# Two-layer graph kernel: softmax steps and type one-hots of the first edge stage cut into parts, front work moved ahead of a wait, 150 instead of 154 edge columns scattered by GpSimd

**Trace summary.** How to read it: one execution, slowest core, us unless ns; L and a number is a source line. 1 busy time by engine, 2 the same in 40 slices (tenths; PEclk the granted TensorE clock), 3 DMA queues, 4 the chain that set the end, 5 groups by cost and what they waited for, 6 DMA issues and landing times.

```text
span 2916.1 us, 39808 instructions
## 1 busy us (share of the span) xinstructions
PE 2467.4 (85%) x9684; PEld 1618.8 (56%) x9684; DVE 1598.1 (55%) x4910; ACT 767.2 (26%) x2309; POOL 1583.7 (54%) x1662
## 2 busy tenths in 40 slices
PE   7999688678866998997889888888888884999994
PEld 3344355445535885444555555555555553888883
DVE  7755565767755424634666766567776665111113
ACT  3599322222313222210111111111111112332331
POOL 1377677777753541003777777577777771222220
PEclk9999899887877999998999989899999986999997
DMA  5311233334434776434555555433333443665565
GB/s 197 129 59 68 77 105 105 98 111 119 120 108 155 235 236 198 173 130 170 173 188 172 183 176 188 142 105 106 105 106 115 122 119 106 206 221 203 200 216 181
DMA packets 210658, 432.23 MB, mean 148 GB/s; under 512 B 39760, under 2 KB 129678, under 8 KB 201006
## 3 DMA queue, kind: packets, MB, share of 16 engines
q1 hardware_dynamic: 131528, 234.19, 23.4%
q0 software_dynamic: 75440, 192.81, 21.9%
q10 hardware_dynamic: 3510, 3.20, 0.3%
HBM read 326.29 MB, written 103.77 MB: 147 GB/s over the span
## 4 chain that ended last, share of the span: by engine, by line
PE 41%; DMA 11%; DVE 3%; issue 3%; POOL 2%; DVEq 1%; ACT 0%; SPq 0%; POOLq 0%; ACTq 0%
DMA Gf<-hx_d,gid 9%; PE pb L692 9%; PE pb L982 7%; PE pb L423 7%; PE pb L969 7%; PE pb L725 6%; POOL Gf L626 2%; PE pb L751 1%; PE pb L757 1%; DVE xc L1098 1%; DMA hst<-y_d 1%; PE pb L809 1%; DVE oh L1068 1%; PE pb L764 0%; PE pb L955 0%
## 5 line engine op out<-in xcount | busy, mean ns | idle before, releaser
L626 POOL DMA_INDIRECT Gf<-hx_d,gid x1245 | 1198.3, 962 | 626.4 <-issue 428.8
L692 PE MATMUL pb<-Gf,oh 128*128 128x256 f32 (+1 forms) x2490 | 802.0, 433 | 245.4 <-DMA Gf<-hx_d,gid 177.1
L692 PEld LDWEIGHTS pb<-Gf,oh 128*128 128x128 f32 x2490 | 463.5, 208 | 528.5 <-issue 200.9
L1098 DVE TENSOR_TENSOR xc<-xc,pb 128x264 f32 (+1 forms) x830 | 348.9, 420 | 300.5 <-PE pb L692 273.2
L423 PE MATMUL pb<-wcat,xT 128*128 128x512 f32 x900 | 377.1, 573 | 3.2 <-ACT hst L464 3.1
L1068 DVE TENSOR_SCALAR oh<-iota,dstl,inv 128x128 f32<-128x128 f32 x830 | 297.1, 359 | 0.1
L1016 ACT ACTIVATE moe<-pb,parT 128x256 f32<-128x256 f32 (+1 forms) x384 | 170.3, 448 | 424.2 <-PE pb L969 418.8
L423 PEld LDWEIGHTS pb<-wcat,xT 128*128 128x128 f32 x900 | 168.7, 192 | 187.4 <-issue 185.0
L1098 DVE TENSOR_TENSOR accb<-accb,pb 128x256 f32 x415 | 172.9, 417 | 166.0 <-PE pb L692 155.6
L654 POOL DMA_INDIRECT y_d<-moe,desr x112 | 111.8, 998 | 264.7 <-DVE moe L1618 241.0
L648 POOL DMA_INDIRECT moe<-xn_d,tokr x112 | 110.0, 982 | 248.1 <-PE pb L957 149.4
(11 more groups left out here) (372 smaller groups left out, 3063.7 us busy)
## 6 DMA issues: line engine op xcount, KB each, us to landing
hx_d<-hst SPq DMA_DIRECT2D x74, 1024.0 KB, 4.2
tmpb<-in_L_ffn_W_dram SPq DMA_DIRECT2D x32, 1024.0 KB, 5.7
accb<-in_L_ffn_W_dram SPq DMA_DIRECT2D x32, 1024.0 KB, 5.8
Gf<-hx_d,gid POOLq DMA_INDIRECT x1245
tmpb<-in_L_ffn_W_dram SPq DMA_DIRECT2D x32, 512.0 KB, 4.1
accb<-in_L_ffn_W_dram SPq DMA_DIRECT2D x32, 512.0 KB, 4.5
moe<-dl_d SPq DMA_DIRECT2D x52, 256.0 KB, 3.7
b2c<-in_L_ffn_b_dram SPq DMA_DIRECT2D x64, 128.0 KB, 5.5
```

The source lines that it names most:

```text
L626: nc.gpsimd.indirect_dma_start(G[:, q, 0:D], None, hx2_d if n == 2 else hx_d, bass.IndirectOffsetOnAxis(gid[:, c:c + 1], axis=0)).then_inc ...
L692: nc.tensor.matmul(pb[bank[c % len(bank)]][:, 0:width], oh[:, k % OHN, :], G[:, q, 0:width], start=True, stop=True).then_inc(s_sg, 1)
L1098: v.tensor_tensor(at, at, pb[bank[c % len(bank)]][:, 0:width], ALU.add).then_inc(s_acc, 1)
```

**Timings so far.**

| | us |
|---|---|
| median of 3 runs | 2917.0 |
| time of the profiled execution | 2918.54 |
| its span | 2916.1 |
| DVE busy | 1598.1 (55%) |
| POOL busy | 1583.7 (54%) |
| PE busy | 2467.4 (85%) |
| last of the 154 scatters starts | 316.13 |
| first gather of the first edge stage starts | 325.75 |
| last gather of the first edge stage starts | 856.34 |
| first gather of the expert stage starts | 898.02 |

**Reference program.**

```python
# N = 3125 nodes of 256 floats, 50000 edges (src, dst sorted by dst), 8 edge types
edge_index = jnp.stack([src, dst])
xn = _layernorm(x)
x = x + _L0_gnn_ref(edge_index, xn, edge_type_8, ...) + _L0_mix_ref(xn[None], ...)[0]
x = x + _L0_ffn_ref(_layernorm(x)[None], ...)[0]          # top 2 of 8 experts
xn = _layernorm(x)
x = x + _L1_gnn_ref(edge_index, edge_type_8, xn, ...) + _L1_mix_ref(xn[None], ...)[0]
x = x + _L1_ffn_ref(_layernorm(x)[None], ...)[0]          # top 2 of 8 experts

# _L0_gnn_ref: one matrix per edge type, gather by source, sum by destination
hx = jnp.einsum('ni,rio->rno', x, weight)
msg = hx[edge_type, src]
agg = jax.ops.segment_sum(msg, dst, num_segments=num_nodes)
# ... + bias + x @ loop_weight, scaled

# _L0_mix_ref: linear attention, 4 heads of 32, 4 memory keys and values
q = jax.nn.softmax(q, axis=-2) * SCALE      # over the 32 features of a head
k = jax.nn.softmax(k, axis=-1)              # over all nodes and the memory keys
context = jnp.einsum('bhdn,bhen->bhde', k, v)
out = jnp.einsum('bhde,bhdn->bhen', context, q)
# ... @ w_out + b_out, RMS norm, + x
```

**Patch.** GpSimd scatters 150 columns instead of 154, so 241 are left to the one-hot products. The type one-hots, one VectorE operation of 128x3328 elements ahead of the first edge stage, become seven operations of at most 64 columns (128x512): the first stays where it was, the others stand in the stage at chunks 8, 16, ... 48, and ScalarE waits for the part that it needs. Seven small pieces of VectorE work, which stood behind that operation, move ahead of the wait for the placed and the scattered columns. In the attention's softmaxes each of six VectorE operations over 25 tiles becomes five over 5 tiles, one in each of five chunks in a row (the key maximum by a sixth operation over the five partial maxima); the chunk numbers of what hangs on them move forward.

```diff
-SCAT = 154
+SCAT = 150
+TG = 64

+        def type_columns(g):
+            cs = slice(TG * g, min(TG * (g + 1), COLS))
+            nc.vector.tensor_tensor(toh[:, cs], typ[:, cs].unsqueeze(2).to_broadcast([128, cs.stop - cs.start, R]),
+                                    iota[:, 0:R].unsqueeze(1).to_broadcast([128, cs.stop - cs.start, R]), ALU.is_equal)\
+                .then_inc(s_toh, 1)

 # VectorE, softmax steps by chunk
-                if c == 4:
+                if c == 1:
                     dve.wait_ge(s_qev, T)
                     ch(v.tensor_scalar(tmp[:, T - 1, 128:256], tmp[:, T - 1, 128:256], padneg, None, ALU.add))
-                    v.tensor_reduce(kmx, kv.rearrange("p t c -> p c t"), X, ALU.max).then_inc(s_v2p, 1)
-                if c == 10:
-                    ch(v.tensor_reduce(q4, qv, X, ALU.max))
-                if c == 15:
-                    v.tensor_tensor(qv, qv, q4b, ALU.subtract).then_inc(s_v2a, 1)
+                if 1 <= c < 1 + TI:
+                    ch.step(v.tensor_reduce(kpart[:, c - 1, :], kv[:, group(1), :].rearrange("p t c -> p c t"), X, ALU.max))
+                if c == 6:
+                    ch.wait()
+                    v.tensor_reduce(kmx, kpart.rearrange("p g c -> p c g"), X, ALU.max).then_inc(s_v2p, 1)
+                if 7 <= c < 7 + TI:
+                    ch.step(v.tensor_reduce(q4[:, group(7)], qv[:, group(7)], X, ALU.max))
...
+                if 13 <= c < 13 + TI:
+                    ch.wait()
+                    last = v.tensor_tensor(qv[:, group(13)], qv[:, group(13)], q4b[:, group(13)], ALU.subtract)
...
-                    v.tensor_tensor(kv, kv, pb[6][:, 0:128].unsqueeze(1).to_broadcast([P, T, 128]), ALU.subtract)\
-                        .then_inc(s_v2a, 1)
+                    last = v.tensor_tensor(kv[:, group(18)], kv[:, group(18)],
+                                           pb[6][:, 0:128].unsqueeze(1).to_broadcast([P, U, 128]), ALU.subtract)
...
-                    ch(v.tensor_reduce(q4, qv, X, ALU.add))
+                    ch.step(v.tensor_reduce(q4[:, group(27)], qv[:, group(27)], X, ALU.add))
...
-                if c == 41:
-                    v.tensor_tensor(qv, qv, q4b, ALU.mult).then_inc(s_v2a, 1)
+                if 33 <= c < 33 + TI:
+                    last = v.tensor_tensor(qv[:, group(33)], qv[:, group(33)], q4b[:, group(33)], ALU.mult)

 # VectorE, first edge stage
+                if n == 0 and c % BT == 0 and 0 < c // BT <= (COLS - 1) // TG:
+                    type_columns(c // BT)

 # ScalarE, first edge stage
-                act.wait_ge(s_toh, 1)
                 def types(c):
+                    if c % TG == 0:
+                        act.wait_ge(s_toh, c // TG + 1)

 # VectorE, end of the front
+            dve.wait_ge(s_par, 16 * 25)
+            dve.wait_ge(s_w0b, 16 * 2 * KC)
+            for k in range(KC):
+                last = v.tensor_scalar(wq0[:, k, :], wq0[:, k, :], gpre[:, k:k + 1], None, ALU.mult)
+                last.then_inc(s_vw, 1)
+            dve.wait_ge(s_sq, T)
+            rsq(r0, 1.0, 0.0, 1e-24, D ** 0.5)
+            dve.wait_ge(s_vw, KC)
+            dve.wait_ge(s_zr, 16)
+            ch(v.memset(cnt, 0.0))
+            v.memset(vv[:, :, 128:129], 1.0).then_inc(s_v2p, 1)
+            ch.step(v.tensor_tensor(gatb[:, 3, :], gatb[:, 0, :], gatb[:, 1, :], ALU.add))
+            ch.step(v.scalar_tensor_tensor(pay[:, :], pay[:, :], 0.0, pay[:, :], ALU.is_ge, ALU.add))
+            ch(v.tensor_scalar(bc[:, 2, :], bc[:, 2, :], D ** 0.5, None, ALU.mult))
             dve.wait_ge(s_sm, EC - SCAT)
             dve.wait_ge(s_recl, 16)
...
             dve.sem_inc(s_srt, 1)
-            v.tensor_tensor(toh, typ[:, :].unsqueeze(2).to_broadcast([128, COLS, R]),
-                            iota[:, 0:R].unsqueeze(1).to_broadcast([128, COLS, R]), ALU.is_equal).then_inc(s_toh, 1)
-            (the moved lines above, from the wait for s_par on)
+            type_columns(0)
             gather_dve(dve, 0, ch)
```

More of the change, by code:

```diff
@@ L841, in done @@
                     ins.then_inc(s_q, 1)
-                if c == 10:
+                if c == 8:
                     pe.wait_ge(s_v2p, 3)
@@ L846, in mixb @@
                     done(nc.tensor.transpose(pb[7][:, P:P + 4], memk[:, :], ident[0:4, 0:4]))
-                if c == 25:
+                if c == 14:
                     pe.wait_ge(s_v2p, 4)
                     done(nc.tensor.matmul(pb[6][:, 0:128], ones[:, :], dg, start=True, stop=True))
-                if 40 <= c < 45:
-                    if c == 40:
+                if 31 <= c < 36:
+                    if c == 31:
                         pe.wait_ge(s_a2v, 2)
-                    for t in range(U * (c - 40), U * (c - 39)):
+                    for t in range(U * (c - 31), U * (c - 30)):
                         nc.tensor.matmul(pb[7][:, 0:129], tmp[:, t, 128:256], vv[:, t, :], start=(t == 0), stop=False)
-                    if c == 44:
+                    if c == 35:
                         done(nc.tensor.matmul(pb[7][:, 0:129], memk[:, :], memv[:, :], start=False, stop=True))
-                if c == 49:
+                if c == 41:
                     pe.wait_ge(s_v2p, 5)
                     done(nc.tensor.transpose(pb[6][:, 0:128], ctxs, ident[:, :]))
-                if c == 52:
+                if c == 45:
                     pe.wait_ge(s_v2p, 6)
@@ L1184, in mixb, with group @@
             def mixb(c):
-                if c == 4:
+                def group(first):
+                    return slice(U * (c - first), U * (c - first + 1))
+                if c == 1:
                     dve.wait_ge(s_qev, T)
                     ch(v.tensor_scalar(tmp[:, T - 1, 128:256], tmp[:, T - 1, 128:256], padneg, None, ALU.add))
-                    v.tensor_reduce(kmx, kv.rearrange("p t c -> p c t"), X, ALU.max).then_inc(s_v2p, 1)
-                if c == 10:
-                    ch(v.tensor_reduce(q4, qv, X, ALU.max))
-                if c == 15:
-                    v.tensor_tensor(qv, qv, q4b, ALU.subtract).then_inc(s_v2a, 1)
-                if c == 20:
+                if 1 <= c < 1 + TI:
[5 more added lines that the diff above has]
+                    ch.step(v.tensor_reduce(q4[:, group(7)], qv[:, group(7)], X, ALU.max))
+                if c == 12:
                     dve.wait_ge(s_q, 2)
@@ L1197, in mixb @@
                     v.tensor_scalar(dg, ident[:, :], mcol, None, ALU.mult).then_inc(s_v2p, 1)
-                if c == 29:
-                    dve.wait_ge(s_q, 3)
-                    v.tensor_tensor(memk[:, :], memk[:, :], pb[6][0:4, 0:128], ALU.subtract)
-                    v.tensor_tensor(kv, kv, pb[6][:, 0:128].unsqueeze(1).to_broadcast([P, T, 128]), ALU.subtract)\
-                        .then_inc(s_v2a, 1)
-                if c == 35:
-                    dve.wait_ge(s_a2v, 1)
-                    ch(v.tensor_reduce(q4, qv, X, ALU.add))
-                    ch(v.reciprocal(qs, qs))
-                if c == 41:
-                    v.tensor_tensor(qv, qv, q4b, ALU.mult).then_inc(s_v2a, 1)
-                if c == 47:
+                if 13 <= c < 13 + TI:
+                    ch.wait()
+                    last = v.tensor_tensor(qv[:, group(13)], qv[:, group(13)], q4b[:, group(13)], ALU.subtract)
+                    if c == 12 + TI:
+                        last.then_inc(s_v2a, 1)
+                if 18 <= c < 18 + TI:
+                    if c == 18:
+                        dve.wait_ge(s_q, 3)
+                        v.tensor_tensor(memk[:, :], memk[:, :], pb[6][0:4, 0:128], ALU.subtract)
+                    last = v.tensor_tensor(kv[:, group(18)], kv[:, group(18)],
+                                           pb[6][:, 0:128].unsqueeze(1).to_broadcast([P, U, 128]), ALU.subtract)
+                    if c == 17 + TI:
+                        last.then_inc(s_v2a, 1)
+                if 27 <= c < 27 + TI:
+                    if c == 27:
+                        dve.wait_ge(s_a2v, 1)
+                    ch.step(v.tensor_reduce(q4[:, group(27)], qv[:, group(27)], X, ALU.add))
+                if c == 32:
+                    ch.wait()
+                    ch(v.reciprocal(qs, qs))
+                if 33 <= c < 33 + TI:
+                    last = v.tensor_tensor(qv[:, group(33)], qv[:, group(33)], q4b[:, group(33)], ALU.mult)
+                    if c == 32 + TI:
+                        last.then_inc(s_v2a, 1)
+                if c == 39:
                     dve.wait_ge(s_q, 4)
@@ L1212, in mixb @@
                     v.scalar_tensor_tensor(ctxs, pb[7][:, 0:128], rden, bmask[:, :], ALU.mult, ALU.mult).then_inc(s_v2p, 1)
-                if c == 51:
+                if c == 43:
                     dve.wait_ge(s_q, 5)
                     v.tensor_copy(ctxT, pb[6][:, 0:128]).then_inc(s_v2p, 1)
-                if c == 54:
+                if c == 47:
                     dve.wait_ge(s_q, 6)
@@ L1285, in gather_dve @@
             q4b = q4.unsqueeze(3).to_broadcast([P, T, 4, 32])
```

(5 more changed lines are left out.)

**Outcome.** About level: a run takes 0.42% less time than it did.

The changed kernel takes 2902.25 us, the median of 5 runs (2901.1 to 2906.87), against 2916.78 us before (2911.34 to 2919.18). The ratio is 0.9958, 95% interval 0.9946 to 0.9969, so 0.42% or about 12 us faster (9 to 16 us). The medians lie 14.5 us apart, inside that interval.

The account below looks back on a forecast made before the run. The prediction took GpSimd, its scatters in the front and its gathers in the first edge stage, to bound the kernel: 5.0 + 6.5 = 11.5 us saved, giving 2905.5 us, between 2900 and 2911.

Parts of the forecast that it names:

- GpSimd is the path: First edge stage: GpSimd's 415 gathers set the pace; delaying or starting GpSimd later is on the path, VectorE's long operations are not.
- What holds a gather back: First edge stage: VectorE operations with two SBUF operands hold starting gathers; three lost 9.0 us, about 6.5 us come back.
- The parts' own price: First edge stage: 17 parts of 0.6 to 0.7 us, each holding only a gather starting within it, cost 2.5 us together.
- Four scatters: Front: four GpSimd scatters fewer save 4 x 1.26 = 5.0 us; four more TensorE columns, estimated 2.3 us, stay inside.
- The moved small work: Front: about 2.3 us of VectorE work fits into 12.88 us of idleness; starts the sums sooner, but not GpSimd.
- The sum: Whole kernel: 5.0 us from scatters plus 6.5 us from held gathers, 11.5 us, all kept to the end: 2905.5 us.

**Why the prediction was right.**

**The main cause.** GpSimd's scatters, then the reload and the index arithmetic that wait for them, then its gathers set the pace up to the end of the first edge stage, and the change takes 12 us off this path in two places. Three of its gathers had stood behind VectorE operations with two operands in SBUF (the type one-hots and two softmax steps on the queries) and lost 9.0 us; cut into parts, these cost 1.8 us. Cutting those three operations alone, everything else as before, made the kernel 0.29% faster (interval 0.19 to 0.39%). And the first gather waited for the last of 154 scatters; four fewer alone made it 0.19% faster (0.10 to 0.28%). Both together gave 0.44%, the full change 0.42%.

**GpSimd is the path (right).** The forecast was that what GpSimd loses or gains in that stage reaches the end. The last gather starts 11.7 us earlier, the expert stage's first gather 11.2 us, the span ends 11.1 us earlier. With ten SBUF additions put into the changed kernel, GpSimd's gathers lost 27.0 us, and the kernel took 27 us more than with ten reductions of the same length (2929.6 against 2902.3 us).

**What holds a gather back (right).** The forecast was that such an operation delays a gather that starts in it until it is done, that reductions and the subtraction that reads PSUM delay none, and that the length of VectorE's operations as such is covered by the eight buffers of gathered rows. Ten more SBUF additions of 3.48 us lengthened ten gathers; ten reductions of 3.48 us at the same chunks lengthened none and left the time at 2902.3 us. A whole PSUM subtraction of 3.50 us, which writes as much to SBUF as the additions do, left the three gathers that started in it at 0.95 us. The held gather ends 0.8 us after the operation, whatever the operation's length (0.68, 0.82 or 3.48 us). This agrees with the Trainium skill, SBUF — State Buffer, section "Who interferes with whom": a VectorE instruction with two SBUF inputs contends with a GpSimd instruction that reads SBUF, and a reduction on this chip never does. The gathers read their row numbers from SBUF. The same section infers that a tensor-tensor operation leaves descriptor generation alone; an indirect DMA as a whole is not left alone here, 0.95 us became 3.59 us. Whether it is the reading of the row numbers or another step that is held, no run here shows. What the forecast left out is that VectorE's short operations hold gathers too, by 0.1 to 0.25 us each, and that one kind of them has a single tensor operand; the numbers stand in the last section.

**The parts' own price (right in kind, mis-sized).** 2.5 us were set down for the 17 parts, each holding only a gather that starts within it. Nine gathers started in a part; five of them lost 1.8 us together, and the four that started in a part's last 0.15 us lost at most 0.02 us each. The five parts of the query subtraction each fell between two gathers' starts. That was luck: with only the three operations cut and four scatters fewer, a gather started in each of these five parts. Even then the first lost 0.46 us and the other four at most 0.02 us each, as the later parts followed in step with the gathers, one every 1.27 us.

**Four scatters (right).** Forecast 5.0 us, measured 4.8 us at the first gather of the changed kernel and 5.6 us with the scatters changed alone. Such differences are noise: two executions with the same 154 scatters began the last one at 316.13 and 315.04 us. The last column product on TensorE moved from 312.3 to 314.9 us, 2.6 us where 2.3 were estimated, still ahead of the end of the reload of the scattered columns at 316.7 us.

**The moved small work (right in outcome, mis-sized).** It was put at 2.3 us in 12.9 us of idle time. It took 5.6 us, from 310.7 to 316.3 us, because it waits 3.4 us for a square root of ScalarE, which is busy until then with the operands of the last columns. It ended 0.4 us before the reload landed: free, but only just. That it starts the sums sooner without a gain was right: the kernel with it left behind the wait, and with only the three operations cut and four scatters fewer, took 2900.5 us, the full change 2902.3 us, the same within the noise.

**The sum.** 5.0 us from the scatters and 6.5 us from the held gathers, 11.5 us, were forecast. The traces show 4.8 + 6.9 us at the last gather and 11.1 us at the end; the ratio says 12.2 us (9.0 to 15.8 us).

**What to carry to other kernels.**

Where GpSimd issues indirect DMAs on the critical path, look for single ones that last several times the usual, and lay VectorE's timeline beside them. In this kernel only the operations with two SBUF operands were worth cutting; reductions of the same length, and a subtraction with one operand in PSUM, held no gather. Tensor-scalar operations with one operand in SBUF are not cleared by this: the short ones here held a gather by 0.1 us. A part shorter than the pitch of the gathers (0.7 to 0.8 us in 1.25 us here) costs at most its own length, and nothing if it falls between two starts. Before work is moved into idle time, look at what it waits for itself, not only at its busy time.

**What the runs showed of the hardware that was not expected.**

A gather already under way is not held. Of the ten additions put in, eight began while a gather was running, 0.05 to 0.84 us after its start, and all eight gathers took 0.95 us; all ten additions took 3.48 or 3.49 us, whether they met a running gather or not. The Trainium skill (SBUF — State Buffer, section "SBUF: two separate sides") describes an exclusive lock that whoever starts first keeps for the whole instruction while the other blocks; here the gather at 350.26 us and the addition at 350.80 us overlapped by 0.41 us and neither became longer, and the measurement decides. So only the start of a gather needs what the addition holds; which step of it that is, no run here shows. After the hold nearly the whole gather is still to be done, 0.8 of its 0.95 us.

The same hold shows in VectorE's short operations. Over the seven profiled executions, 75 gathers started with more than 0.2 us left of a 0.43 us addition with both operands in SBUF, and 72 of them took 1.01 to 1.20 us; the other three started at its very beginning and took 0.95 us. Of 430 gathers that started so in additions with one operand in PSUM, none took over 0.98 us. But two tensor operands are not the whole condition. A tensor-scalar operation of 128x256 float32 elements, with one tensor in SBUF and two scalars for each partition, also held gathers: the 11 that started with 0.21 to 0.27 us left of one took 1.02 to 1.09 us and ended 0.8 us after it, while 17 that started earlier in one took 0.95 us. VectorE's and then GpSimd's timeline of the changed kernel at one of the 11, where nothing else with two operands in SBUF runs:

```profile
835.58 0.41 DVE L1291 TENSOR_SCALAR stage<-xc,sm 128x256 f32 x1
836.35 0.43 DVE L1106 TENSOR_TENSOR xc<-xc,pb 128x264 f32 x1 [0.36 <-PE pb L693]
```

```profile
835.73 1.08 POOL L627 DMA_INDIRECT Gf<-hx_d,gid  x1 [0.30 <-issue]
```

No run here put in a long operation of this kind, so what one would cost is not shown.
